# The last key head's query tiles moved in between the first attention units, with Newton roots on VectorE

## The diff under test

The order of the last key head (7) changes. TensorE runs its tiles 0 and 1, then the score of unit 0, tile 2, the score of unit 1, tile 3, and goes on with unit 2. ScalarE takes the roots of tiles 0 and 1, loads the exp table, and squares tiles 2 and 3 behind the exp and high half of units 0 and 1, without a root. VectorE masks unit 0 between the norms of tiles 0 and 1, then units 1 to 3; after unit 3 it works out the eight inverse roots of tiles 2 and 3 with a bit-shift start and three Newton steps (12 small instructions, each waited for), and norms tile 2 after unit 4 and tile 3 after unit 5, into tiles of their own (`late_unit`, `late_nat`). GpSimd cuts their low halves after those of units 4 and 5, and their DMA transposes are issued behind those of units 4 and 5. The first cut of the output weights moves some tiles earlier on ScalarE and VectorE. The changed lines (context left out but for function heads):

```diff
@@ -132,6 +132,8 @@
+        late_unit = [at(20, D, F32), at(22, D, F32)]
+        late_nat = [at(16, 2 * D, F16), at(18, 2 * D, F16)]
@@ -184,6 +186,7 @@
+        newton = sb("newton", [P, 2 * REP], F32)
@@ -373,13 +376,13 @@
-            def turn_q(kv, t):
+            def turn_q(kv, t, source=None):
-                sp.dma_start_transpose(heads[:, :, (t % QT) * P:(t % QT + 1) * P], q_nat[t]).then_inc(
-                    q_landed[t], 16)
+                sp.dma_start_transpose(heads[:, :, (t % QT) * P:(t % QT + 1) * P],
+                                       q_nat[t] if source is None else source).then_inc(q_landed[t], 16)
             def q_group(kv, par):
@@ -393,7 +396,8 @@
-            q_group(7, 1)
+            turn_q(KV - 1, 0)
+            turn_q(KV - 1, 1)
             def turn_p(g, par, u):
@@ -409,7 +413,12 @@
+                    if g == 1 and u == 4:
+                        for t in (2, 3):
+                            sp.wait_ge(q_landed[t], 16 * KV)
+                    if g == 0 and u in (4, 5):
+                        turn_q(KV - 1, u - 2, late_nat[u - 4])
@@ -477,15 +486,16 @@
-            def q_lo_part(kv, t):
+            def q_lo_part(kv, t, unit, nat):
-                nc.gpsimd.tensor_tensor(q_nat[t][:, D:2 * D], xn[:, t % 2, :], q_nat[t][:, 0:D],
-                                        ALU.subtract).then_inc(q_cut_lo, 1)
-            with pool.Fori(0, KV) as kv:
+                nc.gpsimd.tensor_tensor(nat[:, D:2 * D], unit, nat[:, 0:D], ALU.subtract).then_inc(q_cut_lo, 1)
+            with pool.Fori(0, KV - 1) as kv:
-                    q_lo_part(kv, t)
+                    q_lo_part(kv, t, xn[:, t % 2, :], q_nat[t])
+            for t in range(2):
+                q_lo_part(KV - 1, t, xn[:, t, :], q_nat[t])
             def p_lo_part(k, u):
@@ -495,6 +505,8 @@
+                if k in (4, 5):
+                    q_lo_part(KV - 1, k - 2, late_unit[k - 4], late_nat[k - 4])
@@ -549,14 +561,16 @@
-            def norm_square(n, par, square, source, bias=eps, scale=1.0 / HD):
+            def norm_square(n, par, square, source, bias=eps, scale=1.0 / HD, root=True):
-                wait(act, n_inv, n - 1)
+                wait(act, n_inv, min(n - 1, 16 + T * KV - 2) if isinstance(n, int) else n - 1)
+                if not root:
+                    return
@@ -708,8 +722,8 @@
-            def q_square_of(kv, t):
-                norm_square(16 + 4 * kv + t, t % 2, bank[2 + t % 2], bank[Q_BANKS[t]], eps_q, Q_SCALE / HD)
+            def q_square_of(kv, t, root=True):
+                norm_square(16 + 4 * kv + t, t % 2, bank[2 + t % 2], bank[Q_BANKS[t]], eps_q, Q_SCALE / HD, root)
             def o_cut(kv, par, pieces=range(C)):
@@ -718,10 +732,10 @@
             def q_group(kv, par):
-                    if isinstance(kv, int) and kv + 1 >= KV:
-                        o_cut(0, 0, Q_PIECES[t])
-                    elif not (isinstance(kv, int) and kv == 0):
+                    if not (isinstance(kv, int) and kv == 0):
+                    if isinstance(kv, int) and kv == KV - 2 and t == T - 1:
+                        o_cut(0, 0, [0, 1])
@@ -737,7 +751,9 @@
-            q_group(7, 1)
+            o_cut(0, 0, [2, 3])
+            q_square_of(KV - 1, 0)
+            q_square_of(KV - 1, 1)
@@ -754,7 +770,7 @@
-                        act.wait_ge(q_landed[u - 4], 16 * KV)
+                        act.wait_ge(q_landed[u - 4], 16 * KV if u < 6 else 16 * (KV - 1))
             def attend(g, u):
@@ -762,7 +778,11 @@
-                if u:
+                if isinstance(g, int) and g == 0 and u < 4:
+                    p_hi_part(0, u)
+                    if u < 2:
+                        q_square_of(KV - 1, 2 + u, root=False)
+                elif u and not (isinstance(g, int) and g == 0 and u == 4):
@@ -1131,21 +1151,35 @@
             def q_group(kv, par):
-                    if isinstance(kv, int) and kv + 1 >= KV:
-                        o_cut(0, 0, Q_PIECES[t])
-                    elif not (isinstance(kv, int) and kv == 0):
+                    if not (isinstance(kv, int) and kv == 0):
+                    if isinstance(kv, int) and kv == KV - 2 and t == T - 1:
+                        o_cut(0, 0, [0, 1])
-            q_group(0, 0)
-            q_group(1, 1)
-            with dve.Fori(1, 3) as m:
-                q_group(2 * m, 0)
-                q_group(2 * m + 1, 1)
-            q_group(6, 0)
-            q_group(7, 1)
+            def late_roots():
+                square, root = rms[:].rearrange("p t h -> p (t h)"), inv_rms[:].rearrange("p t h -> p (t h)")
+                dve.wait_ge(n_square, REP * (16 + T * KV))
+                then(nc.vector.tensor_scalar(square, sumsq[:].rearrange("p t h -> p (t h)"), Q_SCALE / HD, EPS * Q_SCALE,
+                                             ALU.mult, ALU.add))
+                then(nc.vector.tensor_scalar(root.bitcast(I32), square.bitcast(I32), 1, None, ALU.logical_shift_right))
+                then(nc.vector.tensor_scalar(root.bitcast(I32), root.bitcast(I32), -1.0, 1597463007.0, ALU.mult, ALU.add))
+                for _ in range(3):
+                    then(nc.vector.scalar_tensor_tensor(newton[:], root, -0.5, root, ALU.mult, ALU.mult))
+                    then(nc.vector.tensor_tensor(newton[:], newton[:], square, ALU.mult))
+                    then(nc.vector.scalar_tensor_tensor(root, newton[:], 1.5, root, ALU.add, ALU.mult))
+            def late_norm(t):
+                n, unit = 16 + 4 * (KV - 1) + t, late_unit[t - 2]
+                nc.vector.scalar_tensor_tensor(
+                    unit.rearrange("p (h n) -> p h n", h=REP), bank[Q_BANKS[t]][:].rearrange("p (h n) -> p h n", h=REP),
+                    1.0 / W_SCALE, inv_rms[:, t % 2, :].unsqueeze(2).broadcast_to([P, REP, HD]), ALU.mult,
+                    ALU.mult).then_inc(n_unit, 1)
+                dve.wait_ge(n_unit, n + 1)
+                nc.vector.tensor_scalar(late_nat[t - 2][:, 0:D], unit, 1.0, None, ALU.mult).then_inc(q_cut_hi, 1)
             def spread_copy(g, pair):
@@ -1178,7 +1212,7 @@
-                    dve.wait_ge(q_cut_lo, T * KV - 3 + u)
+                    dve.wait_ge(q_cut_lo, T * KV - 5 + u)
@@ -1197,6 +1231,24 @@
+            q_group(0, 0)
+            q_group(1, 1)
+            with dve.Fori(1, 3) as m:
+                q_group(2 * m, 0)
+                q_group(2 * m + 1, 1)
+            q_group(6, 0)
+            o_cut(0, 0, [2, 3])
+            q_norm(KV - 1, 0)
+            attend(0, 0)
+            q_norm(KV - 1, 1)
+            for u in range(1, 4):
+                attend(0, u)
+            late_roots()
+            attend(0, 4)
+            late_norm(2)
+            attend(0, 5)
+            late_norm(3)
             def late_lo_piece(p):
@@ -1204,7 +1256,8 @@
-                    attend(g, u)
+                    if g or u >= 6:
+                        attend(g, u)
@@ -1523,15 +1576,11 @@
+                    if isinstance(kv, int) and kv == KV - 1 and t >= 2:
+                        pe.wait_ge(q_landed[t - 2], 16)
+                        pe.wait_ge(n_unit, 16 + T * (KV - 1) + t - 1)
+                        score(0, t - 2)
-            q_group(0, 0)
-            q_group(1, 1)
-            with pe.Fori(1, KV // 2) as m:
-                q_group(2 * m, 0)
-                q_group(2 * m + 1, 1)
             def score(g, u):
@@ -1539,6 +1588,16 @@
+            q_group(0, 0)
+            q_group(1, 1)
+            with pe.Fori(1, KV // 2 - 1) as m:
+                q_group(2 * m, 0)
+                q_group(2 * m + 1, 1)
+            q_group(KV - 2, 0)
+            q_group(KV - 1, 1)
             def values(g, par, pair, c):
@@ -1563,7 +1622,8 @@
             def attend(g, par, u):
-                score(g, u)
+                if not (isinstance(g, int) and g == 0 and u < 2):
+                    score(g, u)
@@ -1576,9 +1636,10 @@
-                if u < 4:
-                    pe.wait_ge(n_unit, 16 + T * KV - 3 + u)
+                if u in (2, 3):
+                    pe.wait_ge(n_square, REP * (16 + T * KV - 3 + u))
+            pe.wait_ge(n_unit, 16 + T * KV)
```

## The computation

```python
q = (hidden_states @ q_proj_w.T).reshape(B, Q, NUM_HEADS, HEAD_DIM).transpose(0, 2, 1, 3)
...
q = rmsnorm(q, q_norm_w)          # w * (x * rsqrt(mean(x*x) + 1e-5)), over the 128 of a head
k = jnp.repeat(k, n_rep, axis=1)
v = jnp.repeat(v, n_rep, axis=1)
k = rmsnorm(k, k_norm_w)
scores = jnp.einsum('bhqd,bhkd->bhqk', q, k) * scale + attention_mask
attn = jax.nn.softmax(scores.astype(jnp.float32), axis=-1).astype(q.dtype)
out = jnp.einsum('bhqk,bhkd->bhqd', attn, v)
```

## Where the time went without the edit

| | |
|---|---|
| median time | 613.6 us |
| the profiled execution's own time | 614.98 us |
| its span | 613.2 us |
| granted TensorE clock | 0.998 of full |
| busy: PE, VectorE, ScalarE, GpSimd | 591.0, 452.7, 399.4, 277.2 us |
| chain that ended last, between 215 and 287 us | TensorE alone, 334 matmuls |
| same chain, 289 to 320 us | mostly ScalarE's exp (L763) and high half (L758) |
| exp (L763), mean of one, with 0.19 us to read its sum | 714 ns |
| high half of a unit (L758), mean | 615 ns |
| masking (L1182), mean; the small reduction after it (L1185) | 687 ns; 155 ns |
| low half on GpSimd: attention (L493), query tile (L483), mean | 1172 ns; 1407 ns |
| scaling a query tile (L867) and its high half (L1101) | 0.69 us; 0.43 us |
| eight ScalarE instructions that square one query tile (L557) | 1.22 us |
| load of the exp table after the last root | 1.28 us |

### Its profile

One profiled execution on the slowest core, in us unless ns is written; L12 is line 12 of the kernel. 1 busy time (PEld: TensorE's weight loads), 2 busy tenths in 40 slices (PEclk: granted clock), 3 DMA queues, 4 the chain that ended last, 5 costly groups with the idle time before them and its releaser, 6 DMA issues.

```text
span 613.2 us, 10541 instructions
## 1 busy us (share of the span) xinstructions
PE 591.0 (96%) x3056; PEld 287.3 (47%) x3056; DVE 452.7 (74%) x1075; ACT 399.4 (65%) x1107; POOL 277.2 (45%) x218
## 2 busy tenths in 40 slices
PE   9999999999999999999799999989999999999996
PEld 7545444444444444443254545435444444446542
DVE  4899885566668788787799999889998454647522
ACT  4869245554556487877999999989998244544100
POOL 0390013344340065555888878878887000002442
PEclk9999999999999999999999999999999999999999
DMA  7931102433431088877899999999999776441311
GB/s 249 425 122 69 69 1 86 162 140 137 160 121 69 1 189 210 203 197 146 156 189 187 190 184 187 184 209 188 181 191 178 193 246 247 167 196 65 89 56 68
DMA packets 180558, 96.70 MB, mean 158 GB/s; under 512 B 170528, under 2 KB 170656, under 8 KB 176672
## 3 DMA queue, kind: packets, MB, share of 16 engines
q1 hardware_dynamic: 178976, 91.95, 61.5%
q0 software_dynamic: 960, 3.15, 1.6%
q10 hardware_dynamic: 576, 1.05, 0.5%
HBM read 52.08 MB, written 2.10 MB: 88 GB/s over the span
## 4 chain that ended last, share of the span: by engine, by line
PE 61%; DVE 16%; ACT 10%; DMA 5%; issue 5%; POOL 2%; SPq 1%; DVEq 0%; ACTq 0%
PE bank L1332 55%; ACT arena L763 3%; DMA arena<-in_ffn_scale 3%; DMA arena<-arena 2%; ACT arena L758 2%; PE bank L1561 2%; PE bank L1363 2%; PE bank L1676 1%; ACT bank L557 1%; DVE arena L1082 1%; DVE arena L1021 1%; DVE ln_st L839 1%; DVE arena L867 1%; DVE arena L1078 1%; DVE arena L835 1%
## 5 line engine op out<-in xcount | busy, mean ns | idle before, releaser
L1332 PE MATMUL bank<-arena 128*128 128x512 f16 (+1 forms) x2436 | 539.6, 379 | 12.3 <-DMA arena<-arena 3.9
L1332 PEld LDWEIGHTS bank<-arena 128*128 128x128 f16 (+1 forms) x2436 | 235.6, 98 | 294.3 <-issue 13.3
L493 POOL TENSOR_TENSOR arena<-arena 128x512 f16<-128x512 f32 x128 | 150.0, 1172 | 32.7 <-ACT arena L758 26.8
L1182 DVE CUSTOM_DVE_ANT_0 arena<-bank,arena 128x512 f32<-128x512 f32 x128 | 87.9, 687 | 15.0 <-PE bank L1332 10.0
L763 ACT ACTIVATE arena<-arena,lift 128x512 f32<-128x512 f32 x128 | 91.4, 714 | 5.1 <-DVE lift L1185 3.9
L835 DVE SCALAR_TENSOR_TENSOR arena<-arena 128x512 f16<-128x512 f32 (+1 forms) x100 | 70.1, 752 | 29.1 <-ACT arena L537 29.0
L758 ACT ACTIVATE arena<-arena 128x512 f16<-128x512 f32 x128 | 78.7, 615 | 0.5 <-DMA arena<-arena 0.5
L537 ACT ACTIVATE arena<-arena 128x512 f16<-128x512 f32 (+1 forms) x100 | 55.8, 616 | 33.9 <-PE bank L1332 19.1
L483 POOL TENSOR_TENSOR arena<-arena 128x512 f16<-128x512 f32 x32 | 45.0, 1407 | 63.1 <-DVE arena L1101 63.1
L557 ACT ACTIVATE bank<-bank 128x128 f32<-128x128 f32 x192 | 50.5, 263 | 23.6 <-PE bank L1332 18.2
L463 POOL TENSOR_TENSOR arena<-arena 128x1024 f32<-128x1024 f32 x11 | 25.9, 2354 | 46.5 <-ACT arena L637 46.5
(11 more groups left out here) (151 smaller groups left out, 491.4 us busy)
## 6 DMA issues: line engine op xcount, KB each, us to landing
arena<-in_stream SPq DMA_DIRECT2D x28, 1024.0 KB, 5.0
arena<-in_ffn_scale SPq DMA_DIRECT2D x11, 768.0 KB, 4.8
arena<-in_ffn_int SPq DMA_DIRECT2D x11, 512.0 KB, 3.3
arena<-arena SPq DMA_TRANSPOSE x160, 3.4
arena<-in_nat SPq DMA_DIRECT2D x2, 1024.0 KB, 10.0
arena<-in_stream ACTq DMA_DIRECT2D x4, 256.0 KB, 6.0
arena<-in_stream SPq DMA_DIRECT2D x4, 256.0 KB, 6.0
arena<-in_x SPq DMA_DIRECT2D x1, 1024.0 KB, 8.9
```

Of the source, the lines that this page charges most:

```text
L493: nc.gpsimd.tensor_tensor(p_nat[u][:, S2:2 * S2], xn[:, (u + 2) % 4, :], p_nat[u][:, 0:S2], ALU.subtract).then_inc(p_lo, 1)
L1182: nc.vector.tensor_tensor_reduce(xn[:, (u + 2) % 4, :], bank[u % 4][:], mask[:, u % 2, :], -1.0, BIG, ALU.add, ALU.min, nmax[:, u % 4, 0:1 ...
L1332: mm = nc.tensor.matmul(out_ap, w, m, start=start and n == 0, stop=stop and n == 3 * len(pairs) - 1, skip_group_check=True)
```

## Forecast, written ahead of the run

TensorE bounds the kernel until 287.1 us; behind it scores run at ScalarE's and GpSimd's pace. Unit 7 landing 2.6 us after TensorE's need, less 0.6 for overlap, gives plus 2.0: 615.6 us, range 611.0 to 617.4.

## On the chip

The edit cost 1.2% of the run time.

The changed kernel takes 621.26 us (median of 4 executions, 619.76 to 621.61) against 613.99 us for the kernel before (613.47 to 614.64): a ratio of 1.012, 95% interval 1.010 to 1.0139. It is slower by 7.3 us. The profiled execution took 619.76 us, with a span of 618.0 us and a mean granted TensorE clock of 0.992.

The account below looks back on a forecast made before the run.

Parts of the forecast that it names:

- the masking of unit 3: VectorE, key head 7: put at 291.4, as unit 3's score waits for tile 3's squares in the changed order.
- the way from there to the exp of unit 5: VectorE serially: masking 0.9, small operations 2.4, masking 0.9, late norm 1.15, masking 0.9; exp at 297.7, against 296.57 before.
- the last part up to the landing of unit 7: From unit 4's high half ending at 299.1, through GpSimd's cuts ending at 306.3, to unit 7 landing at 310.2.
- TensorE's idle time behind the projection: TensorE, partly idle from 287.1 until 301.86: moving two tiles, 24 matmuls, there can fill 5.3 us.
- The first exp, put at some 6 us earlier: ScalarE, start of group 0: the first exp can start some 6 us earlier in the changed order.
- Twelve small operations at 0.2 us, 2.4 us: VectorE, between masking units 3 and 4: twelve chained small operations at 0.2 us each, 2.4 us.
- GpSimd does six cuts in series, 7.2 us: GpSimd, from 299.1: cuts for units 4 to 7 and two late tiles take 7.2 us, ending at 306.3.
- 0.9 us of delay is free: Before the change unit 7 lands at 306.7 and TensorE asks for it at 307.6, so only 0.9 us is free.
- TensorE is full from there, so the delay stays: TensorE, after unit 7's late landing: it is full, so the 2.6 us delay stays to the end.
- 0.6 is taken off for steps that overlap better than estimated: Discount on the summed delay: 0.6 us off for better overlap, leaving plus 2.0 us.
- the prediction's 2.6 us of delay ahead of the discount: Unit 7 lands at 310.2, 2.6 us after TensorE's present need at 307.6.

## Looking back

### Why the prediction was right in its direction and wrong in its size

The prediction was 615.6 us, with a range of 611.0 to 617.4; the kernel took 621.26 against 613.99 before. That it would be slower was right, and so was the lane but for SyncE's part in it; the loss is 7.3 us, not 2. What failed are sizes of terms: the masking of unit 3 came 2.6 us later than the prediction had it, the way from there to the exp of unit 5, with the roots in it, took 1.4 us more, and the last part up to the landing of unit 7 took 0.4 us more, at a pace set by SyncE and not by GpSimd.

**The main cause.** The pace behind the projection is set by a lane that runs through VectorE's masking, ScalarE's exp and high half, GpSimd's low half and SyncE's issue of a DMA transpose, and that lane had hardly any slack: the kernel before issues 19 transposes back to back in 26.26 us, 1.38 us each, TensorE needs 1.40 us for a unit, and the rows of unit 7 (the last that the second half of the first group needs) came only some 0.4 us before TensorE asked for them. The change starts the lane earlier (first exp 5.1 us after tile 1 instead of 9.0), but breaks it between units 3 and 4 and puts two more transposes in it. Three things do it: a cut of the output weights moved ahead of an earlier query tile, where it waits for its load; the chained root operations on VectorE; and the cuts and transposes of the two late tiles in the middle of group 0. With all three taken out the kernel took 614.62 us, 1.0023 (1.0009 to 1.0037) of the time before. From the end of tile 1 to unit 17's turn the changed kernel took 7.0 us more than the kernel before, and in the traces the three were worth 1.0 to 1.4, 2.6 and 1.9 us. Of the 1.9, some 0.9 is a shorter time at the low clock in that execution; but with all three out 5.8 of the 7.0 us were gone. The remaining 1.2 us isn't shown by a run of its own. In the trace with all three out TensorE stood 3.09 us for the second late norm and then ran 21 matmuls in 6.29 us, for 3 us at a granted clock of 0.50, and it, not the lane, came last; by an estimate from its times the low clock is up to 0.7 of the 1.2. The rest, the interleaving itself and VectorE's two late norms, is only argued.

Step by step:

- *TensorE's idle time behind the projection is what can be filled, 5.3 us of work.* The work was moved, but it bought nothing. TensorE waited 3.29, 0.66 and 5.74 us in new places. Idle time of TensorE there is set by the lane and not by how much work TensorE has.
- *Masking of unit 3 at 291.4.* Aligned at tile 1 it came 2.6 us later than that (291.59 in an execution that was 2.4 us ahead). The prediction has no term for the moved weight cut: ScalarE stood 2.36 us for the load at 275.67, and tile 0's norm came late by it. With the cut put back the first score came 2.4 us earlier and unit 3 1.0 to 1.4 us; the kernel took 619.15 us. The other 1.2 us or so stays: even then TensorE stood 0.92, 0.84 and 0.66 us ahead of its scores, for norms and squares. The first exp, put at some 6 us earlier, came 3.9 us earlier (5.1 after tile 1 instead of 9.0).
- *Twelve small operations at 0.2 us, 2.4 us.* They took 4.05 (292.40 to 296.45). Ten took 0.16 to 0.17 us with some 0.03 between them. Two took 1.01 each. The first ended at 293.81, while a subtraction of GpSimd ran from 292.59 to 293.78, and the second at 295.25, with one from 294.06 to 295.22: both ended 0.03 us after GpSimd did. With the nine Newton operations left out, unit 17's turn came 2.60 us earlier.
- *GpSimd does six cuts in series, 7.2 us, and unit 7 lands 3.9 us after its cut; 11.1 us in all from unit 4's high half.* The sum was nearly right (11.5), but through the wrong step. The six cuts took 6.8; the landing came 4.7 us after the cut, as SyncE had five transposes to issue at 1.38 us and got to unit 7's only at 308.6. The prediction takes GpSimd's 1.22 us for the pace of the kernel before; it was SyncE's 1.38. With the two late tiles' cuts and transposes out of the way, unit 7's transpose was issued 2.3 us earlier, TensorE no longer waited at unit 16, and unit 17's turn came 1.9 us earlier (1.0 by that wait, 0.9 by a shorter time at the low clock).
- *0.9 us of delay is free.* By SyncE's pace unit 7 was issued at 303.82 and not at 302.8, so some 0.4 was.
- *TensorE is full from there, so the delay stays.* Right: from unit 17's turn to the end the two kernels took 304.4 and 304.6 us. It isn't a rule for every delay: with the late tiles' cuts and transposes moved behind units 8 and 9 the stretch took 39.4 us, and 2.5 of that came back behind it (302.1 us to the end).
- *0.6 is taken off for steps that overlap better than estimated.* The steps overlapped worse than estimated, not better.

Added up, from the prediction's 2.6 us of delay ahead of the discount: 2.6 more at unit 3's masking, 1.4 more from there to exp of unit 5 (the roots), 0.4 more from the high half to the landing: 7.0, and the traces show 7.0.

**What it was not.** TensorE's wait of 5.74 us for the late norms, behind which 13 matmuls ran in 5 us at a granted clock of 0.53, looks like the cost. With that wait moved behind unit 11 the way from unit 3's score to unit 17's turn took 22.68 us instead of 22.69, and the kernel 624.4 us. But TensorE was only 0.85 us ahead of the lane at unit 16: once the late tiles' cuts and transposes were taken out, this same stall and low clock were the last thing ahead of unit 17.

**A part the prediction didn't have.** The wait ahead of the first score, about 3 us, let TensorE's clock fall in some executions. Of five profiled executions with that wait, two ran the next 33 matmuls in 8.97 and 10.17 us instead of 7.28; in the latter the granted clock stood at 0.50 for 6 us. With the weight cut put back (0.92 us of wait) neither of two did. The changed kernel's profiled execution had none of it, and is the shortest of its four. Behind a wait of 3.1 us ahead of unit 8 it was the same: with the Newton operations left out the clock stayed up (18 matmuls in 4.31 us), and with all three parts out it fell (21 in 6.29). The Trainium skill, "TensorE: Matmul & The Clock Gate", section "What's actually happening", says that the throttled state is the default and activity releases it; the two levels and their order here agree with it. How much of the 1.5 us between the changed kernel's shortest and median execution comes from this stretch is open.

### What to carry to other kernels

An idle engine is a place for work only if nothing of that work runs through the lane that makes it idle. Follow one unit through every engine and through the queue that issues its transfers, take each one's back-to-back pace (here 1.22 us ScalarE and GpSimd, 1.38 SyncE, 1.40 TensorE), and count what the change puts in between on each. Small cuts and loads that a diff moves along with the main work need the same look: what does the instruction wait for in its new place, and who stands behind it in program order.

### What the runs showed of the hardware

- Issuing a DMA transpose of 128 rows by 1024 f16 costs SyncE 1.38 us, back to back (19 in 26.26 us), a slower pace than that of ScalarE and GpSimd in the same lane (1.22 us), though these were busy 5.00 and 4.73 of 5 us.
- Two operations of VectorE on 128x8 elements took 1.01 us instead of 0.17, each ending 0.03 us after a subtraction of GpSimd that ran at the same time. The Trainium skill, "SBUF — State Buffer", section "SBUF: two separate sides", describes a port pair that GpSimd shares, under an exclusive lock, with a VectorE operation that has two inputs in SBUF or runs in a two-port mode: whichever starts second fully blocks until the other's instruction ends. The trace agrees, with these two ends; the second of the two operations has two such inputs, and the mode of the first isn't in the trace. Here a tiny operation took nearly as long as the large one beside it.
- About 3 us without a matmul dropped TensorE's granted clock to 0.50 in two executions and left it at 1.00 in three others of the same code there; in the first two the next 33 matmuls cost 1.7 and 2.9 us more. A wait of 3.1 us at another place did both as well, and behind each wait of 5.7 us (in four executions) the clock was at 0.50.
